# A decoder kernel on eight cores: a running maximum in the first unit of its first cross attention

**Trace summary.** One profiled execution on the slowest core, in us unless ns is written; L12 is line 12 of the kernel. 1 busy time (PEld: TensorE's weight loads), 2 busy tenths in 40 slices (PEclk: granted clock), 3 DMA queues, 4 the chain that ended last, 5 costly groups with the idle time before them and its releaser, 6 DMA issues.

```text
span 212.1 us, 4303 instructions; the slowest of 8 cores (209.8 to 212.1 us)
## 1 busy us (share of the span) xinstructions
PE 198.5 (94%) x1727; PEld 146.1 (69%) x1727; DVE 113.9 (54%) x249; ACT 114.4 (54%) x275; POOL 52.4 (25%) x51
## 2 busy tenths in 40 slices
PE   8877999799999999999988999996999999989995
PEld 8744857687655445434457999894777776679995
DVE  5296536799666574610123361349687987124411
ACT  2328398436856454466444276431567576871762
POOL 5645482220079991000001210133000000002100
PEclk9999999999999999999999999999599999999999
DMA  6999360000000599969940000399000000000000
GB/s 148 235 305 354 129 204 2 0 3 2 0 0 3 109 217 206 211 130 331 352 112 0 5 0 0 70 426 297 3 3 0 3 0 3 2 3 3 0 0 11
DMA packets 3601, 20.57 MB, mean 97 GB/s; under 512 B 545, under 2 KB 1045, under 8 KB 2431
## 3 DMA queue, kind: packets, MB, share of 16 engines
q1 hardware_dynamic: 3583, 20.32, 33.7%
HBM read 15.65 MB, written 0.06 MB: 74 GB/s over the span
## 4 chain that ended last, share of the span: by engine, by line
PE 76%; DVE 11%; DMA 6%; ACT 2%; SPq 2%; issue 1%; POOL 1%; DVEq 0%; ACTq 0%
PE ps L1010 10%; PE ps L668 7%; PE ps L1274 7%; PE ps L1003 7%; PE ps L1265 7%; DMA rows<-in_rows 6%; PE ps L1195 5%; PE ps L117 5%; PE ps L1004 5%; PE ps L1209 4%; DVE xa_MP L803 3%; DVE xa_MX L793 3%; PE ps L526 3%; PE ps L241 3%; PE ps L519 2%; PE ps L941 2%
## 5 line engine op out<-in xcount | busy, mean ns | idle before, releaser
L768 ACT ACTIVATE arena<-ps 125x448 f32<-125x448 f32 x96 | 49.7, 542 | 32.5 <-PE ps L1004 21.9
L803 DVE TENSOR_REDUCE xa_MP<-ps 112x1 f32<-112x500 f32 x72 | 46.0, 675 | 16.0 <-PE ps L668 15.1
L185 POOL TENSOR_TENSOR ln_rstd<-ln_var,minus_half 112x1 f32<-112x1 f32 x9 | 5.0, 555 | 105.3 <-DVE ln_var L169 105.3
L117 PE MATMUL ps<-minus_half 128*128 128x128 f32 x162 | 22.8, 289 | 0.9 <-POOL euler L1530 0.9
L1301 ACT ACTIVATE arena<-ps,consts 128x112 f32<-128x112 f32 x64 | 17.2, 358 | 11.9 <-PE ps L1274 11.9
L117 PEld LDWEIGHTS ps<-minus_half 128*128 128x128 f32 x162 | 21.3, 205 | 2.1 <-issue 1.1
L1010 PE MATMUL ps<-arena,ytw 125*64 125x448 f32 x96 | 22.1, 557 | 0.0
L1195 PE MATMUL ps<-Q,KS 128*125 128x224 f32 x96 | 21.0, 309 | 0.4 <-ACT arena L768 0.4
L1003 PE MATMUL ps<-Q,YH 128*125 128x448 f32 x48 | 20.5, 427 | 0.2 <-ACT arena L768 0.2
L1195 PEld LDWEIGHTS ps<-Q,KS 128*125 128x125 f32 x96 | 16.2, 198 | 5.5 <-ACT arena L768 3.8
L1003 PEld LDWEIGHTS ps<-Q,YH 128*125 128x125 f32 x48 | 8.9, 185 | 15.6 <-ACT arena L768 12.4
(11 more groups left out here) (171 smaller groups left out, 294.6 us busy)
## 6 DMA issues: line engine op xcount, KB each, us to landing
W<-in_w SPq DMA_DIRECT2D x4, 2048.0 KB
KS<-W SPq DMA_DIRECT2D x12, 375.0 KB, 6.9
V<-in_fold SPq DMA_DIRECT2D x1, 1280.0 KB, 16.0
arena<-in_a SPq DMA_DIRECT2D x2, 512.0 KB, 11.3
arena<-in_a SPq DMA_DIRECT2D x1, 1024.0 KB, 4.9
arena<-in_a SPq DMA_DIRECT2D x3, 256.0 KB, 8.6
arena<-in_ctxT SPq DMA_DIRECT2D x1, 750.0 KB, 11.7
arena<-in_ctx SPq DMA_DIRECT2D x1, 672.0 KB
```

Of the source, the lines that this page charges most:

```text
L117: self.nc.tensor.matmul(self.ps[:, bank, 0:128], some, some, start=True, stop=True, skip_group_check=True)
L768: nc.scalar.activation(K.PT[:, st % 2, i, :], K.ps[0:TT, self.SCORE_BANKS[n % 2], 0:UC], ACT.Exp, scale=self.scale).then_inc(self.exp_done, 1)
L803: nc.vector.tensor_reduce(K.xa_MP[0:BR, i:i + 1], K.ps[0:BR, self.MAX_BANKS[n % len(self.MAX_BANKS)], 0:KC], axis=AX.X, op=ALU.max).then_i ...
```

**Starting point.**

| | before |
|---|---|
| median of 3 runs | 213.96 us (213.41 to 214.05) |
| the profiled execution's own time | 215.02 us |
| its span | 212.1 us (cores 209.8 to 212.1 us) |
| TensorE busy over the span | 198.5 us, 94% |
| VectorE, ScalarE busy | 113.9 us, 114.4 us, 54% each |
| partial maxima, `L803` (72 of 500 keys) | 46.0 us of VectorE |
| first maxima, `L793` (8 of 1500 keys) | 13.3 us of VectorE |

**Task.**

```python
# x: (16, 56, 128), ctx_512: (16, 1500, 64)
def _mha(x, y, wq, wk, wv, li1_w, li1_b, lnx_g, lnx_b, lny_g, lny_b, ln3_g, ln3_b, li2_w, li2_b, li3_w, li3_b, causal):
    xn = _ln(x, lnx_g, lnx_b)
    yn = _ln(y, lny_g, lny_b)
    q = jnp.einsum('bsc,hcd->bhsd', xn, wq)
    k = jnp.einsum('btc,hcd->bhtd', yn, wk)
    v = jnp.einsum('btc,hcd->bhtd', yn, wv)
    a = jax.nn.softmax(jnp.einsum('bhsd,bhtd->bhst', q, k) * D ** (-0.5), axis=-1)
    ...
    o = jnp.einsum('bhst,bhtd->bhsd', a, v)
    o = o.transpose(0, 2, 1, 3).reshape(x.shape[0], x.shape[1], H * D)
    x_out = x + o @ li1_w + li1_b
    h = jax.nn.gelu(_ln(x_out, ln3_g, ln3_b) @ li2_w + li2_b, approximate=False)
    return x_out + h @ li3_w + li3_b
# the whole, in order:
x = x + _L0_xattn_ref(_layernorm(x), ctx_512, ...)   # self attention, then the first cross attention (_mha(x, ee, ...), 16 heads)
x = x + _L0_ffn_ref(_layernorm(x), ...)              # mixture of 8 experts
x = x + _L1_xattn_ref(_layernorm(x), ctx_512, ...)   # second cross attention
x = x + _L1_ffn_ref(_layernorm(x), ...)              # mixture of 8 experts
```

**Modification.** In the first unit of the first cross attention the exponentials of the first 500 keys (step 0) use the maximum of those 500 keys alone. The remaining eight parts of the unit's maxima are taken during step 0. At the end of step 0 the difference between the first maximum and that of all 1500 keys is transposed and written into further rows of QM, so that the scores of the steps 1 and 2 get the whole maximum; its exponential is a factor, by which the sum of step 0 is multiplied, and the two sums are added at the unit's end. The schedule of the maxima changes (21 parts instead of 15 in unit 0, 14 instead of 12 in unit 1), the last halves of the queries' work on VectorE and one copy of ScalarE move into the unit, the three y jobs within it stand later (at tiles 5, 7 and 9 instead of 2, 5 and 7, counted from 0), and two v jobs move from in front of it to later places. The diff, cut to its core (blank lines left out):

```diff
@@ -464,8 +464,8 @@
-    BANKS = {"k": (1, 6, 0, 1, 6, 0), "y": (1, 0, 4, 6, 6, 6), "v": (0, 1, 3, 5, 7, 7)}
-    ORDER = "kkkkkkyyyvvyyyvvvv"
+    BANKS = {"k": (1, 6, 0, 1, 6, 0), "y": (1, 0, 4, 2, 2, 2), "v": (3, 5, 3, 7, 7, 7)}
+    ORDER = "kkkkkkyyyyyyvvvvvv"
...
+    DELTA = 32
     def __init__(self, K, name, scale, layer, bg, jobs_at=()):
         self.K, self.scale, self.layer, self.bg, self.jobs_at = K, scale, layer, bg, jobs_at
+        self.running = layer.RUNNING
+        self.rest = NBLK * (NKC - 1) if self.running else 0
+        self.limit = self.rest + UNIT_MAX * (UNITS - 1)
         s = lambda x: K.sem(f"{name}_{x}")
         self.mx_mm, self.mx_read = s("max_scores_done"), s("max_scores_read")
         self.first_mm, self.first_max = s("first_max_scores_done"), s("first_max_done")
...
         self.u_done = s("unit_done")
+        self.mx_all, self.delta_done = s("max_of_all_done"), s("delta_spread_done")
+        self.factor_done, self.part_done = s("factor_done"), s("part_scaled")
     def pe_first_max(self, pe, n):
...
+        if self.running:
+            rows, keys = self.layer.max_operands(0, b, 0)
+            nc.tensor.matmul(K.ps[0:BR, self.PART_BANKS[n], 0:KC], rows, keys, start=True, stop=True).then_inc(self.first_mm, 1)
+            return
         if n >= 2:
             pe.wait_ge(self.first_max, n - 1)
...
     def maxima(self, w, k, i):
-        done = self.layer.MAX_FIRST + UNIT_MAX * w + sum(sum(n) for n in self.layer.MAX_AT[:k]) + sum(self.layer.MAX_AT[k][:i])
-        return range(done, min(done + self.layer.MAX_AT[k][i], UNIT_MAX * (UNITS - 1)))
+        if w == UNITS - 1:
+            return range(0)
+        tiles = [n for unit in self.layer.MAX_AT for step in unit for n in step]
+        at = UNIT_STEPS * STEP_T * w + STEP_T * k + i
+        done = self.layer.MAX_FIRST + sum(tiles[:at])
+        return range(min(done, self.limit), min(done + tiles[at], self.limit))
+    def max_of(self, n):
+        if n < self.rest:
+            return 0, n // (NKC - 1) * NKC + 1 + n % (NKC - 1)
+        return 1 + (n - self.rest) // UNIT_MAX, (n - self.rest) % UNIT_MAX
+    def max_bank(self, n):
+        return self.REST_BANKS[n] if n < self.rest else self.MAX_BANKS[(n - self.rest) % len(self.MAX_BANKS)]
     def pe_max(self, pe, n):
...
                 pe.wait_ge(*r)
-        if n >= len(self.MAX_BANKS):
-            pe.wait_ge(self.mx_read, n - len(self.MAX_BANKS) + 1)
+        same = [q for q in range(n) if self.max_bank(q) == self.max_bank(n)]
+        if same:
+            pe.wait_ge(self.mx_read, same[-1] + 1)
...
             pe.wait_ge(self.first_max, NBLK)
+            if self.running:
+                columns = K.xa_MP[0:BR, :].rearrange("p (b k) -> p b k", b=NBLK)[:, :, 0]
         else:
-            pe.wait_ge(self.mx_done, w)
-            pe.wait_ge(self.row_done, NBLK * w)
+            pe.wait_ge(self.mx_done, w + self.running)
+            pe.wait_ge(self.row_done, NBLK * (w + self.running))
+            if w == 1 and self.running:
+                pe.wait_ge(*self.layer.high_ready)
+                pe.wait_ge(*self.layer.low_ready)
             if w >= 2:
                 pe.wait_ge(self.layer.finished, w - 1)
-        nc.tensor.transpose(K.ps[0:NBLK, self.ROW_BANK, 0:BR], K.xa_MX[0:BR, :], K.ident[0:BR, 0:BR]
-                            ).then_inc(self.mt_done, 1)
+        nc.tensor.transpose(K.ps[0:NBLK, self.ROW_BANK, 0:BR], columns, K.ident[0:BR, 0:BR]).then_inc(self.mt_done, 1)
+    def pe_delta_rows(self, pe):
+        nc, K = self.K.nc, self.K
+        pe.wait_ge(self.mx_done, 1)
+        pe.wait_ge(self.row_done, NBLK)
+        nc.tensor.matmul(K.ps[self.DELTA:self.DELTA + NBLK, self.ROW_BANK, 0:BR], K.xa_MX[0:BR, :], K.ident[0:BR, 0:BR],
+                         start=True, stop=True).then_inc(self.mt_done, 1)
+    def pe_delta(self, pe):
+        K, rows = self.K, slice(self.DELTA, 2 * self.DELTA)
+        pe.wait_ge(self.row_done, 2 * NBLK)
+        for r in self.layer.delta_ready():
+            pe.wait_ge(*r)
+        K.nc.tensor.matmul(K.ps[:, self.VALUE_BANKS[1], 0:UC], K.YLM[rows, 0:128], K.QM[rows, 0:UC], start=True, stop=True
+                           ).then_inc(self.delta_done, 1)
+    def value_bank(self, st):
+        w = st // UNIT_STEPS
+        return self.K.ps[:, self.VALUE_BANKS[(w + (self.running and st > 0)) % 2], :]
     def pe_scores(self, pe, st, i):
...
         if t == 0:
-            pe.wait_ge(self.row_done, NBLK * (w + 1))
+            pe.wait_ge(self.row_done, NBLK * (w + 1 + (self.running and w > 0)))
             for r in self.layer.scores_ready(w):
...
                 pe.wait_ge(*r)
-        last = self.layer.pe_values(self.K.ps[:, self.VALUE_BANKS[w % 2], :], w, t,
-                                    self.K.PT[:, st % 2, 2 * half:2 * half + 2, :])
+        part = self.running and w == 0
+        if part and t == STEP_T:
+            pe.wait_ge(self.factor_done, 1)
+        first, final = t == 0 or part and t == STEP_T, t == NTT - 2 or part and t == STEP_T - 2
+        last = self.layer.pe_values(self.value_bank(st), w, t, self.K.PT[:, st % 2, 2 * half:2 * half + 2, :], first, final)
         last.then_inc(self.pv_done, 1)
...
+            if st == 1 and self.running:
+                self.pe_values(pe, 0, 0)
+                self.pe_delta_rows(pe)
+                self.pe_values(pe, 0, 1)
+                self.pe_delta(pe)
             for i in range(STEP_T):
...
+    def act_delta(self, act):
+        nc, K = self.K.nc, self.K
+        rows = slice(self.DELTA, self.DELTA + NBLK)
+        act.wait_ge(self.mt_done, 2)
+        for b in range(NBLK):
+            nc.scalar.mul(K.QM[rows, BR * b:BR * b + BR], K.ps[rows, self.ROW_BANK, 0:BR], K.minus_block[rows, b:b + 1]
+                          ).then_inc(self.row_done, 1)
+        act.wait_ge(self.delta_done, 1)
+        nc.scalar.activation(K.part[:, :], K.ps[:, self.VALUE_BANKS[1], 0:UC], ACT.Exp, scale=self.scale
+                             ).then_inc(self.factor_done, 1)
     def act_max_rows(self, act, w):
         nc, K = self.K.nc, self.K
-        act.wait_ge(self.mt_done, w + 1)
+        act.wait_ge(self.mt_done, w + 1 + (self.running and w > 0))
         for b in range(NBLK):
             nc.scalar.mul(self.layer.max_rows(w)[:, BR * b:BR * b + BR], K.ps[0:NBLK, self.ROW_BANK, 0:BR],
                           K.minus_block[0:NBLK, b:b + 1]).then_inc(self.row_done, 1)
...
+            if st == 1 and self.running:
+                self.act_delta(act)
             for i in range(STEP_T):
...
                                      scale=self.scale).then_inc(self.exp_done, 1)
                 if w >= 1 and (k, i) == (1, 0):
                     self.act_finish(act, w - 1)
-                if st == 0 and i == 0:
-                    self.layer.act_value_bias(act)
+                if st == 0 and i == 1:
+                    self.layer.act_later(act)
...
     def dve_first_max(self, dve, n):
         nc, K, b = self.K.nc, self.K, self.layer.FIRST_BLOCKS[n]
         dve.wait_ge(self.first_mm, n + 1)
+        if self.running:
+            nc.vector.tensor_reduce(K.xa_MP[0:BR, NKC * b:NKC * b + 1], K.ps[0:BR, self.PART_BANKS[n], 0:KC], axis=AX.X, op=ALU.max
+                                    ).then_inc(self.first_max, 1)
+            return
...
+        if i == 0 and w + self.running >= 2:
+            dve.wait_ge(self.mx_done, w - 1 + self.running)
+            if w == 1:
+                dve.wait_ge(self.mt_done, 1)
+        nc.vector.tensor_reduce(K.xa_MP[0:BR, i:i + 1], K.ps[0:BR, self.max_bank(n), 0:KC], axis=AX.X,
                                 op=ALU.max).then_inc(self.mx_read, 1)
         if i == UNIT_MAX - 1:
...
+            dve.wait_ge(self.mt_done, w + self.running)
+            nc.vector.tensor_reduce(K.xa_MX[0:BR, :], parts, axis=AX.X, op=ALU.max).then_inc(self.mx_done, 1)
+        else:
+            dve.wait_ge(self.first_max, NBLK)
+            nc.vector.tensor_reduce(K.xa_MX[0:BR, :], parts, axis=AX.X, op=ALU.max).then_inc(self.mx_all, 1)
+            dve.wait_ge(self.mx_all, 1)
+            nc.vector.tensor_tensor(K.xa_MX[0:BR, :], parts[:, :, 0], K.xa_MX[0:BR, :], ALU.subtract).then_inc(self.mx_done, 1)
     def dve_values(self, dve, o, w):
         if not self.layer.UNIT_BY_ACT:
             dve.wait_ge(self.pv_done, 2 * UNIT_STEPS * (w + 1))
...
+            self.layer.dve_join(self.value_bank(1), self.K.part).then_inc(self.u_done, 1)
+    def dve_part(self, dve):
+        K = self.K
+        dve.wait_ge(self.pv_done, 2)
+        dve.wait_ge(self.factor_done, 1)
+        K.nc.vector.tensor_tensor(K.part[:, :], self.value_bank(0)[:, 0:UC], K.part[:, :], ALU.mult).then_inc(self.part_done, 1)
     def dve_finish(self, dve, o, w):
         dve.wait_ge(self.zb_done, w + 1)
...
+            if st == 1:
+                self.layer.dve_later(dve, o)
             for i in range(STEP_T):
                 for n in self.maxima(w, k, i):
```

(94 more changed lines are left out.)

6 lines of the change are left out of this document (5 added, 1 removed).

**Predicted.** VectorE was taken to bound the stretch before unit 0, with TensorE and VectorE busy inside it. 213.96 + 1.3 + 0.4 + 0.2 - 0.6 = about 215.3 us; range 212.6 to 216.9 us.

**After the run.** Run time went up by 1.7%.

The changed kernel takes 218.23 us as the median of 4 runs (217.20 to 218.77), the kernel before 214.00 us on the same chip (4 runs): a ratio of 1.017, 95% interval 1.013 to 1.022. The change costs about 4.2 us (2.8 to 4.7 us by that interval). The profiled execution of the changed kernel took 217.20 us.

What follows compares the result with a forecast made beforehand.

Steps and rivals of the forecast that it cites:

- the gain in front of unit 0: Before unit 0: four reductions over 500 keys instead of 1500 let scores start near 46 us, not 49.5; gain about 3.5 us.
- The move of the two v jobs: In front of unit 0: the v jobs moved away find idle TensorE time elsewhere and cost about 0.2 us.
- the lead is spent inside unit 0: Inside unit 0: transpose for unit 1 at 64.6 us against 63.27 us before, so the lead goes and 1.3 us are lost.
- VectorE's 20 parts: Inside unit 0: 20 parts of maxima where 12 were needed, 12.0 us of VectorE's 16.9 us, plus 2.7 us of waits.
- the 0.6 us that ScalarE's catching up was to save: ScalarE, having caught up meanwhile, saves TensorE 0.6 us of waits.
- Unit 1 and the later places: Two more parts in unit 1 add 0.4 us of TensorE; the moved v jobs add 0.2 us.

**Why the prediction was wrong.**

Two losses make up the 4.2 us, and the prediction had only part of one of them. The path through the first cross attention is 2.2 us longer on every core, where 1.3 us were forecast. On top of it TensorE's granted clock falls from 2.4 to 1.2 GHz in front of unit 0 on some cores: on three of eight in the profiled execution, each of which is another 1.5 to 1.6 us late by it. In every run two or three cores have a low mean clock, and the slowest core, which is what is timed, was one of these in all four runs.

**The step that failed is the gain in front of unit 0, taken as 3.5 us for the kernel's time.** It was added up with the full-clock time of TensorE's work there, 1.94 us for the second group of query products. On cores 1, 2 and 6 of the profiled execution that group took up to 3.66 us (core 6), and the transpose of the first maxima came only 1.8 to 2.2 us earlier than before instead of 3.4 us. With eight filler products put into this stretch, every core kept its clock (0 of 32 core executions with a low mean clock, from 11 of 32), all eight cores needed 8.02 to 8.04 us to that transpose, and the kernel took 217.15 us, 1.1 us less by the medians although the filler costs every core 1.1 us.

**On a core of full clock that gain was right.** About 3.5 us were forecast up to the first scores; the transpose came 3.4 us earlier and the first score 4.0 us earlier (12.34 to 8.34 us after the first query product).

**What lets the clock fall is narrowed down, not settled.** The move of the two v jobs, for which the prediction gave 0.2 us, isn't it, by the order of the program: they stand behind the second query products, 8.3 us after the first one, and the changed kernel's clock falls 5.2 to 5.6 us after it. TensorE isn't idler ahead of that place than it was: on core 6 it is busy for 2.42 of the 3 us ahead of the fall, in the kernel before for 1.76 of the 3 us ahead of the same products (40.1 to 43.1 us on core 0), and that core kept its clock. What differs there is the kind of work: 4 products of 500 columns instead of 9, and four products of one column (1.05 us) that the change puts ahead of the second query products. Neither was tried alone, and the changed kernel with the v jobs put back was not run. The v jobs do hold the clock at another place: the kernel before with nothing but them moved takes 216.58 us, ratio 1.009 (1.005 to 1.012), with a low clock on 41 of 48 cores. TensorE there waits 1.91 us for the first maxima where they had stood, a wait that the changed kernel doesn't have. The two cores of full clock in its profiled execution are only 0.3 us late, so the 0.2 us were nearly right for the jobs' own work.

**How much of the 4.2 us is the clock is an estimate.** A core with the low clock is 2.2 + 1.5 = 3.7 us late at the first expert product (3.7 to 3.9 us on cores 1, 2 and 6), and the interval of the measured loss is 2.8 to 4.7 us. The filler kernel gives 2.2 us for the clock, the sum of 1.1 us won and 1.1 us paid; but the intervals of its ratio and of the changed kernel's overlap. Between executions the price differs: in the profiled one a core of full clock, whose inputs landed later, was only 0.3 us faster than the slowest. The kernel before pays for low clocks too (19 of 120 core executions in 15 runs): in the profiled execution at the first maxima of the second cross attention, where one of the moved v jobs now stands. On its core 6 they cost 2.0 us behind the first expert product (91.8 us instead of 89.8 us); none of the eight cores of the changed kernel shows that, nor of the kernel with the v jobs alone moved. This takes something off the loss.

**That the lead is spent inside unit 0 was right, and its size, in part by luck.** The transpose for unit 1 was forecast 1.3 us late; on cores of full clock it is 1.4 us late. Unit 0 takes 18.8 us from its first score to that transpose instead of 13.4 us. Of the added 5.4 us, the handoff at the end of step 0 is 1.3 us (measured by leaving it out), the twelve reductions of unit 1 are 0.9 us (measured by cutting their columns to a tenth), the eight added reductions 0.3 us (the same way), and 2.9 us stay with all of that off: 1.7 us of added busy time of TensorE and 1.2 us of its waits, whose causes were not split. The reason given, that VectorE's 20 parts pace the unit, was too simple: cutting the twelve parts took 5.2 us of work from VectorE and only 0.9 us from the unit. The three engines take turns: a handoff through VectorE, TensorE, ScalarE and TensorE, and y jobs whose VectorE half stands in front of maxima that TensorE waits for.

**A second term failed, the 0.6 us that ScalarE's catching up was to save.** Nothing in the trace stood behind it, and it never came: from the transpose for unit 2 to the last value product the cores take 30.3 us, before and after. Unit 1 and the later places cost what was forecast, 0.5 us and 0.3 us, where 0.4 and 0.2 us had been given. So the loss at full clock is 2.0 us at the last value product and 2.2 us at the first expert product, and stays there to the end (89.8 us from there, on all eight cores after the change and on six before).

The windows of the kernel before, core 6, at the second cross attention:

```profile
148.00:151.00 3.00, 2.50 (x10) 1.82 (x9) 1.30 (x3) 1.53 (x5) 0.00 (x0) 0.50 0.09 29
```

The Trainium skill, "TensorE: Matmul & The Clock Gate", section "What's actually happening", says that a gate sets TensorE's clock by how busy the engine has been of late, between the two levels. The levels agree with this case: 0.50 here, 1.00 on the cores that kept their clock. That TensorE's work decides agrees with the filler, which took the low clocks from 11 of 32 to 0 of 32; the busy time alone does not tell core 6 (2.42 of 3 us) from core 4 (2.40 of 3 us), which kept its clock.

**What to carry to other kernels.**

Work that fills TensorE's wait on the critical path isn't free to move: it can be what holds the clock (with two v jobs moved and nothing else, 216.58 us and a low clock on 41 of 48 cores). Nor is a shortened stretch sure to keep its clock because TensorE is busier in it. After a change, read the granted clock of every core, since the slowest one is timed and one page shows one core only. A running maximum takes the reductions out of the front of a unit, but its correction is a round trip through three engines with the next scores behind it, and it pushes the next unit's maxima into a shorter time; compare the whole stretch to the next fixed point, not the first score.

**What the runs showed of the hardware that was not expected.**

- In the kernel with only the v jobs moved, the clock fell behind a wait of TensorE of 1.91 us and products of one column each (core 6: granted clock 1.00 in 45.4 to 48.4 us, 0.50 in 48.5 to 55 us). Cores 3 and 7 had a wait of 1.90 us and the same products, and kept their clock.
- TensorE counts as busy in the products of one column (1.05 us for four of them, 8 records, at full clock), and its busy share did not tell which core would lose its clock: in the changed kernel it was busy for 2.42 of the 3 us ahead of the fall on core 6, and for 2.40 of 3 us in the same place on core 4, which kept it.
- The same program in the same run kept the clock on some cores and not on others, in the same stretch: 0.57 in 43 to 47 us on cores 1, 2 and 6, 1.00 on the rest. With eight products of 128 columns (1.05 us for each four) put in, it was kept on all.
- The costs inside one unit added up: four edits measured singly gave 25.75 us to the transpose for unit 1 with all of them together, and the kernel that has them all showed 25.73 to 25.75 us on eight cores. The edits were measured in one execution each, which agree within 0.05 us between cores of full clock.
